# DLRM dot interaction: a group's Gram product as two 64-column matmuls in place of one of 128 columns

### Which function is being tuned?

```python
e = jnp.stack([tbl_0[ids[:, 0]], tbl_1[ids[:, 1]], ...], axis=1)   # 512 x 32 x 256
iu, ju = jnp.triu_indices(32, k=1)
z = jnp.einsum('bnd,bmd->bnm', e, e)[:, iu, ju]                    # 512 x 496
h = jnp.concatenate([z, dense_ctx], axis=1)                        # 512 x 512
h = jnp.maximum(h @ W_top1 + b_top1, 0.0)                          # 512 x 512
h = jnp.maximum(h @ W_top2 + b_top2, 0.0)                          # 512 x 256
y = h @ W_top3                                                     # 512 x 1
```

### What does the change do?

The Gram product of a group and chunk was one matmul with 128 columns of weights and 128 moving columns. It becomes two, with 64 columns of weights and the same 64 as the moving operand: samples 0 and 1 go to PSUM partitions 0 to 63, samples 2 and 3 to partitions 64 to 127. The two off-diagonal 64 x 64 quarters, which nothing reads, are no longer computed. `P` is 128 and `CHUNKS` is 2.

```diff
+TILE = 64
@@ gram(k, n)
                 for g in range(unit(k, n)[1]):
                     for c in range(CHUNKS):
-                        e = embT[:, n % 2, c, g, :]
-                        last = pe.matmul(gram_ps[n % 2][:, g, :], e, e,
-                                         start=(c == 0), stop=(c == CHUNKS - 1))
+                        for t in range(0, P, TILE):
+                            e = embT[:, n % 2, c, g, t:t + TILE]
+                            last = pe.matmul(gram_ps[n % 2][t:t + TILE, g, t:t + TILE], e, e,
+                                             start=(c == 0), stop=(c == CHUNKS - 1))
                 last.then_inc(gram_done, 1)
```

### Where does the old version spend its time?

The page is one execution under the profiler, slowest core; times in us unless marked ns, Lnnn a source line. Parts: engine busy times, 40 slices in busy tenths (PEclk is TensorE's granted clock), DMA queues, the critical chain, the costliest instruction groups (busy, mean ns, idle before and its releaser), DMA issues.

```text
span 183.9 us, 3303 instructions
## 1 busy us (share of the span) xinstructions
PE 138.8 (75%) x1104; PEld 131.8 (72%) x1104; DVE 81.4 (44%) x332; ACT 76.3 (42%) x323; POOL 121.7 (66%) x133
## 2 busy tenths in 40 slices
PE   0040469875989999585979999666889997965995
PEld 0030369874989799584979799556889897954994
DVE  2000027864541278453540369744621298698001
ACT  0021107764540267443450257633521287588101
POOL 2777777777777777777777777778778778750000
PEclk9999999999999999798799999997899999999699
DMA  1269943333333333333333333333333333330000
GB/s 15 86 180 338 351 135 95 108 118 94 105 115 103 100 114 102 98 114 102 98 114 105 94 114 108 94 114 106 98 110 112 93 112 112 94 107 7 0 0 0
DMA packets 8059, 19.62 MB, mean 107 GB/s; under 512 B 2657, under 2 KB 2785, under 8 KB 8050
## 3 DMA queue, kind: packets, MB, share of 16 engines
q0 software_dynamic: 6144, 16.79, 30.8%
q1 hardware_dynamic: 1474, 2.72, 4.5%
q10 hardware_dynamic: 432, 0.00, 0.1%
HBM read 19.50 MB, written 0.00 MB: 106 GB/s over the span
## 4 chain that ended last, share of the span: by engine, by line
POOL 51%; PE 20%; issue 19%; DVE 4%; DMA 4%; POOLq 1%; ACT 0%
POOL emb L167 51%; PE gram_ps L337 6%; PE mlp_ps L347 5%; PE gram_ps L347 4%; DVE dots L134 3%; DMA emb<-in_tables,rows 3%; PE embT_ps L321 3%; PE mlp_ps L357 2%; DMA ids_sb<-in_ids 1%; POOLq L49 1%; DVE rows L242 0%; PE mlp_ps L362 0%; DVE h2T L272 0%; DVE embT L250 0%; ACT y_sb L211 0%
## 5 line engine op out<-in xcount | busy, mean ns | idle before, releaser
L167 POOL DMA_INDIRECT emb<-in_tables,rows x128 | 121.2, 947 | 41.1 <-issue 38.4
L337 PE MATMUL gram_ps<-embT 128*128 128x128 f32 x512 | 67.1, 289 | 3.9 <-DVE embT L250 3.5
L337 PEld LDWEIGHTS gram_ps<-embT 128*128 128x128 f32 x512 | 64.5, 205 | 5.1 <-DVE embT L250 3.9
L134 ACT ACTIVATE dots<-gram_ps 32x32 f32<-32x32 f32 (+3 forms) x272 | 50.2, 185 | 37.1 <-PE gram_ps L337 34.3
L321 PE MATMUL embT_ps<-ident,emb 128*128 128x128 f32 x256 | 37.9, 295 | 34.0 <-DMA emb<-in_tables,rows 34.0
L134 DVE COPY dots<-gram_ps 32x32 f32<-32x32 f32 (+3 forms) x272 | 51.2, 188 | 19.7 <-PE gram_ps L337 16.0
L321 PEld LDWEIGHTS embT_ps<-ident,emb 128*128 128x128 f32 x256 | 31.0, 151 | 37.1 <-DMA emb<-in_tables,rows 26.3
L250 DVE COPY embT<-embT_ps 128x512 f32<-128x512 f32 (+1 forms) x34 | 22.3, 659 | 33.8 <-DMA dense<-in_dense_t 20.7
L190 ACT ACTIVATE embT<-embT_ps 128x512 f32<-128x512 f32 (+1 forms) x34 | 19.5, 572 | 25.3 <-PE embT_ps L321 24.6
L347 PE MATMUL mlp_ps<-dots,w 128*128 128x128 f32 x128 | 16.9, 296 | 4.8 <-DVE dots L134 4.8
L347 PEld LDWEIGHTS mlp_ps<-dots,w 128*128 128x128 f32 x128 | 16.2, 209 | 5.6 <-issue 3.2
(11 more groups left out here) (12 smaller groups left out, 10.0 us busy)
## 6 DMA issues: line engine op xcount, KB each, us to landing
emb<-in_tables,rows POOLq DMA_INDIRECT x128, 2.8
w<-in_w SPq DMA_DIRECT2D x8, 256.0 KB, 5.1
w<-in_w SPq DMA_DIRECT2D x1, 512.0 KB, 8.7
ids_sb<-in_ids SPq DMA_DIRECT2D x1, 65.0 KB, 1.9
dense<-in_dense_t SPq DMA_DIRECT2D x1, 32.0 KB, 8.3
w<-in_w ACTq DMA_DIRECT2D x1, 1.0 KB, 2.1
b<-in_b ACTq DMA_DIRECT2D x1, 2.0 KB, 1.8
b<-in_b ACTq DMA_DIRECT2D x1, 1.0 KB, 1.8
```

What stands on the lines that cost most here:

```text
L134: return copy(dst, src.rearrange("i g j -> i j g"), *args)
L167: pool.indirect_dma_start(emb[:, slot, :], None, tables, bass.IndirectOffsetOnAxis(rows[h][:, g:g + 1], 0),).then_inc(signal(k, slot), 16)
L337: last = pe.matmul(gram_ps[n % 2][:, g, :], e, e, start=(c == 0), stop=(c == CHUNKS - 1))
```

### How long did it take before?

| | |
|---|---|
| time, median of 3 runs | 185.7 us (184.18, 185.70, 185.72) |
| span of the profiled execution | 183.9 us |
| TensorE matmuls busy | 138.8 us (75%) |
| TensorE weight loads busy | 131.8 us (72%) |
| VectorE busy | 81.4 us (44%) |
| ScalarE busy | 76.3 us (42%) |
| GpSimd busy | 121.7 us (66%) |

### What happened to the run time?

Slower: a run takes 1.1% more time than it did.

| | before | after |
|---|---|---|
| median of 8 runs each | 185.69 us | 187.5 us |
| lowest and highest | 184.18, 185.79 us | 185.75, 188.33 us |
| ratio, 95% interval | | 1.0114 [1.0076, 1.0152] |
| span of the execution shown | 183.9 us | 183.9 us |
| mean granted clock of that execution | 0.963 | 0.926 |

A forecast was written before the change was run, and what follows sets the result against it. The prediction took GpSimd's gathers to bound the kernel; 0.3 us less of Gram behind the last landing made 185.7 into 185.4 us, yet its last line predicted 185.2 us, between 183.4 and 187.0 us.

The forecast's parts named there:

- Bound by gathers: Whole kernel: 128 GpSimd gathers, one every 1.25 us, some 160 us without a break; TensorE's savings before the end lengthen waits.
- the one begun at 161.65 us: End of the gathers: the last gather shown, whose rows the prediction expected at about 165.6 us.
- Some overlap of the halves, some cost of changing: Gram records: half-array pairs partly side by side, with some cost for changing between whole and half array; net 0.3 us less.
- 0.3 us less at the end: Behind the last landing: the shorter Gram saves 0.3 us, so 185.7 becomes 185.4 us.
- the Gram's 0.91 us behind the last landing: Eight Gram records at 114 ns each after the last rows land, the only part there that the change touches.
- The clock as a mere spread: Layer one behind the pause: a low clock may cost one execution 1.87 us and another not; earlier times spread by 1.5 us.
- 1.87 us at stake: Layer one: its first 32 records took 5.44 us where the next 32 took 3.57 us.
- The strongest way to slower: Gram records cost 114 ns whatever their width: a unit's 1.8 us becomes 3.6 us, the kernel about 203 us; called unlikely.
- records are bound by streaming: Gram matmuls: the reason given why the 203 us case was unlikely; 64 columns would take about 57 ns.
- The chance of 0.12: Whole kernel: the probability given to slower by over 1%, beside 0.73 for within 1% and 0.15 for faster.

### Why was the prediction wrong?

**The main cause.** The changed kernel took 187.5 us in place of 185.69, and most of what it lost, it lost behind the last gather, where the layers lie on the path: there TensorE's granted clock was at its lower level (0.50 of full, that is 1.2 of 2.4 GHz) for longer. In a traced execution of 187.1 us the last rows were there at 165.68 us, as before the change (165.67 us), and the clock was at 0.50 from before 168 to 176 us; layer one's first 32 records took 6.51 us where the kernel before had taken 5.44 us and where they take 3.84 us at full clock. With nine matmuls of no use in the pause ahead of the last layer one, and nothing else changed, the changed kernel took 185.04 us in place of 187.73, and in the execution traced the clock stayed at 1.00. The same nine took the kernel before from 186.06 to 184.51 us. So of the 1.8 us between the two kernels' medians some 1.3 us went with that pause. What is left with the nine in both is not clear of noise: their ratios to the kernel before have the intervals [0.9972, 1.0055] and [0.9913, 1.0003], which overlap. How often the clock is low at the end was not counted: only two executions of the changed kernel have traces, and in the other, its fastest, the clock fell as before the change. In the slow one it had begun to fall before 168 us (0.68 from 165 to 168 us), ahead of the place where the nine matmuls stand, at 168.50 us.

**Bound by gathers: right.** The prediction said that GpSimd's gathers, one every 1.25 us, set the pace and that what TensorE saves lengthens its waits. It did: waits for rows went from 34.0 to 51.4 us, and the last gather's rows came at the same time. (The rows that came at 165.6 us before the change were those of a gather begun at 162.89 us, and not of the one begun at 161.65 us that the prediction took them for.)

**Some overlap of the halves, some cost of changing: right in kind.** The prediction put a pair of half-array records between 114 ns, one after the other, and half of that, side by side. Over a whole unit a pair takes 68 ns where one whole record took 112 ns. With the whole product made twice over, the added pairs took 59 ns each, and in the trace of the changed kernel the second record of a pair starts 5 to 8 ns behind the first. So the halves run almost wholly side by side, and by these numbers some 0.14 us of a unit's 1.08 us is a fixed cost. The transposes between the Gram products take 0.15 us more for a unit (1.02 against 0.87 us). The Trainium skill says, in "TensorEngine Tiling (Array Packing)", Key Properties, that different tiles can load weights and multiply in parallel, and that changing the tiling mode drains TensorE. The trace agrees with the first by the 59 ns; the 0.14 and 0.15 us are what a drain would look like, though no run here measured them alone.

**0.3 us less at the end: wrong, none of it was seen.** The prediction put the Gram's 0.91 us behind the last landing on the path, and took 0.3 us off it. (Its sum gave 185.4 us and its last line 185.2 us, with no term for the 0.2 us.) After the change the chain went through VectorE's copies instead. Timeline of VectorE after (start us, us):

```profile
161.25 1.61 DVE L125 COPY dots<-gram_ps 32x28 f32<-32x28 f32 x8 [0.67 <-PE gram_ps L329]
162.89 0.42 DVE L241 COPY embT<-embT_ps 128x256 f32<-128x256 f32 x1
...
167.31 3.02 DVE L125 COPY dots<-gram_ps 32x14 f32<-32x14 f32 x16
```

Nine microseconds of copies in a row, from 161.25 to 170.33 us, ended with layer one's start at 170.38 us, the very time of before, though the last units' Gram was shorter. Once that row of copies has begun, its length sets layer one's start. It began that late because the Gram ahead of it stood behind transposes that waited until 159.46 us for rows; those rows took 3.89 us to come, where the last gather's took 2.73 us before the change. By an estimate from these numbers, with 2.73 us the row could have begun some 1.1 us sooner, and the last units' Gram would have been on the path again.

**The clock as a mere spread: wrong, and this step cost the sign.** The prediction saw the low clock behind the pause, with 1.87 us at stake, and saw that the pause would grow a little. It then took the clock as chance, which one execution pays and another doesn't, and left it out of its sum. But the change moves the odds: the mean clock was 0.954 to 0.981 in 25 runs of the kernel before and 0.889 to 0.926 in the eight runs after, and the low stretch now could reach from the last landing through layer one's first half. The term that stood at nothing was worth some 1.3 of the 1.8 us by which the medians moved. In the traced execution of 187.1 us TensorE was busy 0.33 us from 153 to 156 us, and the clock was at 0.50 from 156 to 159 us. The Trainium skill says, in "TensorE: Matmul & The Clock Gate", section HAM oscillation, that bursts with waits for DMA between them can leave TensorE at the lower clock again and again; the row agrees.

**The strongest way to slower: not what came.** Two half-array records took 59 to 68 ns together and not 228 ns, and nothing near the 203 us of that case was seen. But the reason given against it, that records are bound by streaming, doesn't hold in general: with 128 columns of weights and half the moving columns a record still took 108 ns, against 112 ns. The chance of 0.12 that the prediction gave to slower by over 1% rested on this case, so that the time did come out 1.1% slower is no credit to it.

**What in the change lowers the clock: partly open.** Two simple answers fell. Idle time alone: with 128 columns of weights and 64 moving columns TensorE waited only 25.8 us for rows, and the mean clock was 0.88; the clock fell behind a wait, as in the kernel before, but then stayed at 0.50 from 86 to 98 us while TensorE was busy for 11.80 of the 12 us, where the kernel before was back at 1.00 by 92 us. Half-array matmuls as such: with the whole Gram product made twice over on them the mean clock was 0.981 to 0.991. With chunk 0 multiplied twice it was 0.935 to 0.972, with a ratio to the kernel before of 1.0006 [0.9958, 1.0054]. So the clock rose with the Gram work that was put back on half-array matmuls. But half of the product on the whole array, with a mean clock of 0.862 to 0.926, gave a ratio of only 1.0021 [0.998, 1.0062], and this is not explained.

Nor does a mean clock give the time. With the nine matmuls in the last pause it was 0.907 to 0.926, as low as without them, and the changed kernel took 2.7 us less. And the kernel with the product made twice was 0.7% slower than the one before at the highest clock of all; in its trace VectorE's last row of copies began late, behind rows that took 4.21 us to come and a Gram of 2.04 in place of 1.79 us.

**What is left.** With the nine idle matmuls in both kernels the changed one is 0.5 us slower by the medians, of 1.8 us without. That rest was not resolved. The traces show one candidate that no run tested: between 155 and 159.5 us the changed kernel's traces have a fetch of 16 KB of instructions, those of the kernel before have none, and in its fastest execution the wait for late rows lies there. With the nine in both, transposes of the last batch waited until 160.01 us for their rows in the changed kernel, and the same ones began at 158.76 us without a wait in the kernel before.

### What carries over to other kernels?

When TensorE isn't the bound, its saved time becomes waits, and the waits can lower its clock where it does lie on the path: look at the granted clock in the last stretch, and price the layers there at both levels (here the same 32 records took 3.84 us at full clock and 6.51 us mostly at the lower one) before calling such a change neutral. A pause that can't be removed can be filled: nine idle matmuls ahead of the last layer took the kernel before from 186.06 to 184.51 us, in an interval that just touches 1, and the changed one from 187.73 to 185.04 us. And a saving counts only where the chain stays on the engine that made it; here VectorE's row of copies took the chain over.

### What did the runs show of the hardware?

- Two fp32 matmuls of 64 columns on the two halves of the array run almost wholly side by side: an added pair of records takes 59 ns against 112 ns for a whole one, 68 ns with the fixed cost of a unit's burst.
- With 128 columns of weights, 64 moving columns are hardly cheaper than 128: 108 ns against 112 ns a record.
- A TensorE that hardly pauses can still be at the lower clock: it was busy for 11.80 of 12 us at a clock of 0.50 from 86 to 98 us, in the kernel with 128 columns of weights and 64 moving columns.
